# A transpose and its copy moved from the end of an attention step to behind the next step's scores

## The edit

On TensorE the transpose of block n + 3 at the end of `attend(n)` is now the transpose of block n + 2 in `attend(n)`, right behind the scores. On ScalarE the copy of its result to `xT` goes from the end of a step to the front of the next. The same blocks are transposed and copied, with the same waits for the same counts; only the places in the two queues are others.

```diff
@@ ScalarE
             def attend(n):
+                if 0 <= n + 2 < NB:
+                    act.wait_ge(S["xT_mm"], n + 3)
+                    a.activation(xT[0:D, :], bank_x[0:D, 320:320 + P], ACT.Copy).then_inc(S["xT_ready"], 1)
                 m = n - LAST - 1
...
                 if 0 <= n + 1 < NB:
                     exps(n + 1, 1)
-                if n + 3 < NB:
-                    act.wait_ge(S["xT_mm"], n + 4)
-                    a.activation(xT[0:D, :], bank_x[0:D, 320:320 + P], ACT.Copy).then_inc(S["xT_ready"], 1)
@@ TensorE
                     last.then_inc(S["s_mm"], 1)
+                if 0 <= n + 2 < NB:
+                    pe.wait_ge(S["xn_ready"], ((n + 2) // OCT + 1) * OCT)
+                    if n > -2:
+                        pe.wait_ge(S["v_ready"], n + 2)
+                    t.transpose(bank_x[0:D, 320:320 + P], xn_all[:, n + 2, :], ident).then_inc(S["xT_mm"], 1)
                 if 0 <= n - 1 < NB:
                     outputs(n - 1, 1)
...
                     turn(n, 1)
-                if n + 3 < NB:
-                    pe.wait_ge(S["xn_ready"], ((n + 3) // OCT + 1) * OCT)
-                    if n > -3:
-                        pe.wait_ge(S["v_ready"], n + 3)
-                    t.transpose(bank_x[0:D, 320:320 + P], xn_all[:, n + 3, :], ident).then_inc(S["xT_mm"], 1)
                 if 0 <= n < NB:
                     pe.wait_ge(S["v_ready"], n + 1)
                     outputs(n, 0)
```

## What the kernel has to compute

```python
h = W[x] + pe[None, :, :]
# attention on _layernorm(h); WINDOW 128, SHIFT 64, HEADS 8
xp = jnp.roll(xp, -shift, axis=1)
xw = xp.reshape(Bb * nW, WINDOW, C)
qkv = xw @ qkv_weight.T + qkv_bias
q, k, v = (qkv[0], qkv[1], qkv[2])          # per window and head
attn = jnp.einsum('whqd,whkd->whqk', q * scale, k)
attn = attn + rpb + mask
attn = jax.nn.softmax(attn, axis=-1)
out = jnp.einsum('whqk,whkd->wqhd', attn, v).reshape(Bb * nW, WINDOW, C)
out = out @ proj_weight.T + proj_bias
h = h + jnp.roll(out, shift, axis=1)
# then, on _layernorm(h): graph attention over 262144 edges and 16384 nodes
# (segment max, exp, segment sum) gives scores of 4 experts; the top 2 are mixed
h = h + out_experts
```

## Baseline

| What | Value |
|---|---|
| Time, median of 3 runs | 3409.76 us (3409.61 to 3410.75) |
| Profiled execution, its own time | 3408.35 us |
| Span of its trace | 3406.6 us |
| TensorE busy in the span | 2437.5 us, 72% |
| VectorE busy | 2444.4 us, 72% |
| ScalarE busy | 1619.0 us, 48% |
| GpSimd busy | 1957.9 us, 57% |
| Transposes of line 1181, first and last start | 544.4 us and 1238.4 us |
| From 960 to 1040 us, busy: TensorE, VectorE, ScalarE | 62.87, 63.72 and 63.44 us of 80 |

### Profiler output for the unedited kernel

How to read it: one execution, slowest core, us unless ns; L and a number is a source line. 1 busy time by engine, 2 the same in 40 slices (tenths; PEclk the granted TensorE clock), 3 DMA queues, 4 the chain that set the end, 5 groups by cost and what they waited for, 6 DMA issues and landing times.

```text
span 3406.6 us, 45027 instructions
## 1 busy us (share of the span) xinstructions
PE 2437.5 (72%) x15097; PEld 1341.4 (39%) x15097; DVE 2444.4 (72%) x6679; ACT 1619.0 (48%) x3903; POOL 1957.9 (57%) x1991
## 2 busy tenths in 40 slices
PE   0011115777777778999999999999999999999000
PEld 0011104555555553444544444444444444444000
DVE  7999997888887765666666666666666666666277
ACT  0011104777777764545554555545454545554034
POOL 5661006714111127777777777777777777777572
PEclk6555557999999988999999999999999999999555
DMA  3000000000000000111111111111111111111234
GB/s 111 16 18 5 0 13 11 14 8 5 4 4 4 4 6 13 34 38 34 39 34 38 33 38 34 38 34 37 35 28 38 34 38 34 38 34 35 71 90 120
DMA packets 145898, 107.62 MB, mean 32 GB/s; under 512 B 70961, under 2 KB 138470, under 8 KB 144774
## 3 DMA queue, kind: packets, MB, share of 16 engines
q1 hardware_dynamic: 82085, 78.38, 7.0%
q0 software_dynamic: 63584, 26.38, 6.0%
HBM read 51.32 MB, written 53.29 MB: 31 GB/s over the span
## 4 chain that ended last, share of the span: by engine, by line
POOL 44%; DVE 21%; issue 16%; PE 11%; ACT 7%; DMA 1%; SPq 0%; DVEq 0%; POOLq 0%
POOL room L355 41%; DVE room L425 6%; DVE room L426 6%; PE bank L1137 3%; PE bank L1130 2%; ACT prT L998 2%; PE four L1149 2%; POOL late L369 2%; ACT attn_room L993 2%; PE bank L1181 1%; DVE attn_room L699 1%; ACT qx L1018 1%; PE bank L1163 1%; POOL a_tab L347 1%; PE bank L1192 1%
## 5 line engine op out<-in xcount | busy, mean ns | idle before, releaser
L355 POOL DMA_INDIRECT room<-node_rows,src_i x1472 | 1406.2, 955 | 448.6 <-issue 448.6
L1223 PE MATMUL four<-rb_sb,ids 128*128 128x512 bf16 x3072 | 935.4, 387 | 67.3 <-DVE prT L771 59.2
L771 DVE TENSOR_TENSOR prT<-four,late 128x512 f32<-128x512 f32 x576 | 396.3, 688 | 436.9 <-PE four L1223 435.8
L1223 PE MATMUL four<-late,ids 128*128 128x512 bf16 x1536 | 593.3, 386 | 0.0
L1038 ACT ACTIVATE ids<-bank,mine_f 128x256 bf16<-128x256 f32 x768 | 300.8, 474 | 609.4 <-PE bank L1214 609.4
L1223 PEld LDWEIGHTS four<-rb_sb,ids 128*128 128x128 bf16 x3072 | 300.1, 100 | 442.8 <-DVE prT L771 74.4
L1223 PE MATMUL four<-rb_sb,spot_sb 128*128 128x512 bf16 x1536 | 456.9, 379 | 0.0
L777 DVE TENSOR_REDUCE room<-prT 128x16 f32<-128x512 f32 x576 | 389.5, 676 | 18.4 <-DVE bank L828 0.5
L347 POOL DMA_INDIRECT a_tab<-rows_sb,addr_i x128 | 128.8, 1006 | 472.3 <-DVE rows_sb L719 351.5
L993 ACT ACTIVATE attn_room<-attn_room,nmin 128x128 f32<-128x128 f32 x1024 | 326.3, 403 | 12.2 <-DVE nmin L699 12.2
L699 DVE CUSTOM_DVE_ANT_0 attn_room<-rb_sb,four 128x128 f32<-128x128 f32 x1024 | 232.2, 282 | 97.6 <-PE four L1149 97.6
(11 more groups left out here) (301 smaller groups left out, 3891.1 us busy)
## 6 DMA issues: line engine op xcount, KB each, us to landing
scan_rows<-room SPq DMA_DIRECT2D x32, 768.0 KB, 3.5
room<-node_rows,src_i POOLq DMA_INDIRECT x1472
expert_out<-eo SPq DMA_DIRECT2D x32, 512.0 KB, 3.0
room<-expert_out SPq DMA_DIRECT2D x16, 1024.0 KB, 5.6
a_tab<-xn_all SPq DMA_DIRECT2D x4, 1024.0 KB, 7.4
room<-a_tab SPq DMA_DIRECT2D x32, 128.0 KB, 2.1
room<-in_edges SPq DMA_DIRECT2D x2, 1024.0 KB, 5.9
h_sb<-in_emb,tok_i POOLq DMA_INDIRECT x128, 2.4
```

Source lines behind the costliest of these rows:

```text
L355: gp.indirect_dma_start(nodes[:, c % 2, j, :], None, node_rows, bass.IndirectOffsetOnAxis(ap=src_i[:, c * C + j:c * C + j + 1], axis=0)).t ...
L771: v.tensor_tensor(prod[n % 2], pick_ps[n % 2][:, :].rearrange("p (f l) -> p f l", f=16), low_one[:, j:j + 1, :].to_broadcast([P, 16, LOW]) ...
L1223: last = t.matmul(pick_ps[k][:, :], spot[n % AHEAD][:, top, k * P:(k + 1) * P], piece[:, top, :, :], start=top + m == 0, stop=top == TOP - ...
```

## Measured

Faster: a run takes 1.3% less time than it did.

The changed kernel took 3364.93 us (median of 4 runs, 3364.34 to 3365.61) against 3410.26 us for the kernel before in the same measurement: a ratio of 0.9867, 95% interval 0.985 to 0.9884. That is 45.3 us less; between the two profiled executions it is 43.1 us (3408.35 and 3365.28).

What follows compares the result with a forecast made beforehand. The prediction took the longest chain of waits through TensorE, VectorE and ScalarE to bound each of 128 attention steps. Savings of 32 and 3 us, less 4, left about 31 us off 3409.8: 3379 us, between 3368 and 3393.

Steps and rivals of the forecast that it cites:

- A step without second transposes saves about 0.45 us: Attention stage, TensorE: 0.36 us of outputs and 0.12 us of v leave the chain; 72 steps give 32 us.
- The transpose's own time stays in the chain: TensorE queue: the transpose's 0.27 us stay, now between the scores and the next outputs.
- the copy to xT has room: ScalarE: the copy to xT has room, as the product that reads it waits for the projection.
- The way to a slower kernel: ScalarE: copy to xT delays the product reading xT2, 0.2 us in 56 steps, 3421 us; chance of slower 0.04.
- Second transposes: 0 to 0.1 us saved a step, 3 us in 56 steps: TensorE: they wait for the reciprocal; of 0.27 us gained the moved transpose takes 0.27 back; 0.05 us a step counted.
- steps with that work had been put at nothing: Attention stage: some steps carry VectorE's sorting work and save nothing, part of the 4 us taken off.
- 4 us taken off because VectorE has little room: VectorE: little room once the scores come sooner, and steps with sorting work save nothing; 4 us taken off.
- none of the three engines is full in a step: Attention stage's 128 steps: none of TensorE, VectorE and ScalarE is full, so the longest chain sets the step.
- 32 less 4: Attention stage: 72 steps at 0.45 us are 32 us, with 4 us off for VectorE's room and sorting work.
- The sum of 31 us: Whole kernel: 32 us plus 3 us, less 4 us, about 31 us left of 3409.8.
- The later stages only start sooner: Stages after attention, bound by GpSimd's gathers: they should only start sooner.

## Review

### Why the forecast had the direction and missed the size

**The main cause.** The kernel became 45.3 us faster because the first half of the outputs no longer stands behind the wait for a copy of v that it doesn't use. It reads the v of a block two before. In TensorE's queue it stood behind the transpose of the input, and that transpose waited for the newest copy of v: 106 times and 119.5 us of idle time between 500 and 1130 us. With the outputs alone put ahead of that transpose, and nothing else changed, the kernel took 3371.1 us against 3411.8, nine tenths of the gain, and the attention stage (from the first residual add to the last) 654.9 us, against 691.6 before and 649.7 after the whole change. With the whole change in place but the outputs made to wait for the newest v, it took 3404.4 us, 7.4 less than before. The Trainium skill says, in "PSUM — Partial Sum Buffer", section "Engine vs sequencer instructions", that matmuls start and complete in program order; the trace agrees, as the outputs, whose inputs were there, ran 0.27 us behind the start of the transpose until they were put ahead of it.

**A step without second transposes saves about 0.45 us (0.36 of outputs and 0.12 of v).** Second transposes are those of two finished blocks for the graph stage (L1192), which every other step holds from block 16 on. The forecast is right where VectorE has room: 5.08 us became 4.60. Outputs alone ahead of the transpose gave 0.35 us; the rest came with the transpose's move and the scores' wait for q instead of v. The 0.12 us for v was too small for what that wait costs alone: with the scores made to wait for v in the changed kernel, the step was 0.27 us longer, and the kernel took 3386.4 us. The copy of v ends 0.12 us behind that of q, and the scores then started 0.24 us behind it, where they start 0.09 us behind that of q.

**The transpose's own time stays in the chain, and the copy to xT has room.** Right: the moved transpose is 0.23 us of the chain after, between the scores and the outputs. The way to a slower kernel, ScalarE's copy to xT holding up the one to xT2, did not show: no kind of step got longer than before. But the move of the transpose was no gain where second transposes follow. With the outputs alone moved, three of the four kinds of such steps took 5.58, 5.57 and 5.07 us, against 5.86, 5.80 and 5.28 with the whole change: the transpose had been hidden in the wait for the reciprocal.

**Second transposes: 0 to 0.1 us saved a step, 3 us in 56 steps.** This is the step that failed: these steps saved about 16 us. The forecast had them wait for VectorE's reciprocal and took how soon it ends from one such step for all 56. But the steps differ with n mod 8, as VectorE works through a different piece of the layer norms in each. In the step that was read (n mod 8 = 0) the reciprocal ended 0.37 us ahead of the second transposes, and VectorE has a piece of about 0.7 us ahead of `kx` and the reciprocal. There and at 2 the bound was right: these steps saved 0.01 and 0.07 us as a rule, 2.2 us in all with two larger ones near the end. In the steps of n mod 8 = 4 and 6 the pieces are 0.1 to 0.2 us each, and the reciprocal ended 0.82 and 0.79 us ahead. Those 28 steps saved 14.0 us, 0.52 and 0.49 us each as a rule; one that carries the sort's work gave 1.6 of it (7.82 us became 6.19), though steps with that work had been put at nothing. After the change the second transposes start 0.10 to 0.11 us behind the reciprocal's end in all four kinds, and they bound these steps: with them and their wait moved behind the scores, the steps of n mod 8 = 0 and 2 fell from 5.86 and 5.80 to 5.26 us, and the kernel took 3349.5 us. How much of that is the wait for the reciprocal and how much their own 0.38 us stays open.

**4 us taken off because VectorE has little room.** Right in kind, but the forecast also said that none of the three engines is full in a step, and in one step of eight that is wrong. From one residual add to the next, the steps of n mod 8 = 3 took 5.05 us in the kernels before and after and in all four experiments, and VectorE's rows show 0.00 us of idle time in them. At n mod 8 = 1 and 7 its idle time went from 0.35 us before to 0.00 after. At 3 VectorE goes from one piece to the next without a gap, in the timeline of the kernel after:

```profile
949.06 0.95 DVE L714 RECIPROCAL late<-bank 128x128 f32<-128x128 f32 x1
949.93 0.63 DVE L629 TENSOR_TENSOR late<-xn_all 128x512 f32<-128x512 f32 x1
950.47 0.20 DVE L719 COPY rows_sb<-bank 128x48 f32<-128x48 f32 x1
950.58 0.28 DVE L689 TENSOR_TENSOR oT<-late 128x128 f32<-128x128 f32 x1
950.78 0.68 DVE L632 TENSOR_REDUCE ln_var<-late 128x8 f32<-128x512 f32 x1
951.38 0.28 DVE L699 CUSTOM_DVE_ANT_0 attn_room<-rb_sb,four 128x128 f32<-128x128 f32 x1
```

Together the steps without second transposes gave 25.7 us (7.2 in the first 16 and 18.5 behind them), where 32 less 4 had been forecast. The sum of 31 us fell short of the stage's 41.9 us by the second transposes' 13 us, less 2 us that the others brought less.

**The later stages only start sooner.** Right: from the last residual add to the end, 2150.1 us became 2149.0.

### What to carry to other kernels

In an engine's queue, ask of each instruction that stands behind a wait whether it needs that wait; what doesn't, and is long, goes ahead of it into the idle time, and that can be most of what a larger reordering brings. Where the work beside a loop changes from step to step, read one step of each kind before a bound is multiplied by the number of steps: here the slack ahead of the second transposes was 0.37 us in one kind and 0.79 us in another. When the first wait is gone, the next one stands close behind it: here the second transposes with their wait for the reciprocal, 17.7 us of the stage once they were moved behind the scores too. And an engine that is full in one kind of step sets a floor there, which its mean busy share doesn't show.

### What was not expected of the hardware

The scores started 0.24 us after the copy of v when they waited for it, while a transpose started 0.14 us and the first half of the outputs 0.04 us after the same copy. The instructions behind such a wait differ in how soon they start, by up to 0.2 us a step, which is 40% of what the change saved in a step; the runs don't show why.
